# Masked self attention: the biased, half-masked keys written by ScalarE instead of VectorE

## The diff under test

With biases, ScalarE writes the four key tiles right behind the queries, as activations with a scale and a bias per partition: the scale is the half mask, and the bias is the key bias times the half mask, made once at the start by two small VectorE instructions. VectorE's step for the keys is left out there. The function's second use, without biases, keeps its keys on VectorE.

```diff
-            bqs, ones_row = sb("bqs", [P, KC]), sb("ones_row", [1, P])
+            bqs, bkh, ones_row = sb("bqs", [P, KC]), sb("bkh", [P, KC, 2]), sb("ones_row", [1, P])
...
                     m.then_inc(q_in, 1)
+                    if biases:
+                        for c in range(KC):
+                            for e in range(2):
+                                m = nc.scalar.activation(kM[:, c, e, :], ps_qk[:, 1, c, :], ACT.Identity, bias=bkh[:, c, e:e + 1],
+                                                         scale=g["half"][:, e:e + 1])
+                        m.then_inc(k_in, 1)
...
                     nc.vector.tensor_scalar(bqs[:], bqk[:, 0, :], float(HD) ** -0.5, None, ALU.mult)
+                    for e in range(2):
+                        nc.vector.tensor_scalar(bkh[:, :, e], bqk[:, 1, :], g["half"][:, e:e + 1], None, ALU.mult)
...
-                            if biases:
-                                m = nc.vector.tensor_scalar(kM[:, c, e, :], ps_qk[:, 1, c, :], bqk[:, 1, c:c + 1],
-                                                            g["half"][:, e:e + 1], ALU.add, ALU.mult)
-                            else:
-                                m = nc.vector.tensor_scalar(kM[:, c, e, :], ps_qk[:, 1, c, :],
-                                                            g["half"][:, e:e + 1], None, ALU.mult)
+                            m = nc.vector.tensor_scalar(kM[:, c, e, :], ps_qk[:, 1, c, :], g["half"][:, e:e + 1], None, ALU.mult)
...
-                    if has(1):
+                    if has(1) and not biases:
                         keys(k + 1)
...
-                keys(0)
+                if not biases:
+                    keys(0)
```

## The program it belongs to

```python
def proj(w, b):
    y = jnp.einsum('bsh,oh->bso', x, w) + b
    return y.reshape(bsz, seq_len, N_HEADS, HEAD_DIM).transpose(0, 2, 1, 3)
q = proj(wq, bq)
k = proj(wk, bk)
v = proj(wv, bv)
scores = jnp.einsum('bhqd,bhkd->bhqk', q, k) * scale
causal = jnp.tril(jnp.ones((seq_len, seq_len), dtype=bool))
scores = jnp.where(causal, scores, -jnp.inf)
attn = jax.nn.softmax(scores, axis=-1)
out = jnp.einsum('bhqk,bhkd->bhqd', attn, v)
out = out.transpose(0, 2, 1, 3).reshape(bsz, seq_len, hidden)
return jnp.einsum('bsh,oh->bso', out, wo) + bo
```

## Where the time went without the edit

| what | value |
|---|---|
| time, median of 3 runs (lowest, highest) | 2128.36 us (2124.32, 2128.82) |
| time of the profiled execution | 2127.22 us |
| its span | 2125.4 us |
| granted TensorE clock, mean of the span | 0.887 |
| VectorE busy, 53 to 106 us | 44.61 of 53.00 us |
| ScalarE busy, 53 to 106 us | 36.14 of 53.00 us |
| TensorE matmuls busy, 53 to 106 us | 41.56 of 53.00 us |
| VectorE, one key write (mean) | 403 ns |
| ScalarE, one query write (mean) | 410 ns |

### One profiled run, no edit

How to read it: one execution, slowest core, us unless ns; L and a number is a source line. 1 busy time by engine, 2 the same in 40 slices (tenths; PEclk the granted TensorE clock), 3 DMA queues, 4 the chain that set the end, 5 groups by cost and what they waited for, 6 DMA issues and landing times. The chain is left out here.

```text
span 2125.4 us, 29943 instructions
## 1 busy us (share of the span) xinstructions
PE 1676.0 (79%) x8294; PEld 1101.7 (52%) x8294; DVE 1227.1 (58%) x2782; ACT 895.8 (42%) x2804; POOL 701.1 (33%) x672
## 2 busy tenths in 40 slices
PE   5787778454455548877999999999999777999975
PEld 3555533152222336663666666666666644777643
DVE  3888579859766545544665666666665241232245
ACT  3656500142133127783554555545554311333311
POOL 0333167102343621114434343434443056000175
PEclk9989889656666869998999999999999878999988
DMA  3111800010111210020000000000010332333232
GB/s 99 41 41 45 330 0 0 0 36 16 39 56 59 76 34 13 12 107 13 8 6 5 7 7 5 5 7 7 5 47 0 124 104 104 97 102 106 91 99 87
DMA packets 68347, 108.56 MB, mean 51 GB/s; under 512 B 9819, under 2 KB 55515, under 8 KB 67547
## 3 DMA queue, kind: packets, MB, share of 16 engines
q1 hardware_dynamic: 58563, 83.26, 11.7%
q0 software_dynamic: 8704, 23.08, 3.5%
q10 hardware_dynamic: 1008, 1.31, 0.2%
HBM read 60.04 MB, written 41.29 MB: 48 GB/s over the span
## 5 line engine op out<-in xcount | busy, mean ns | idle before, releaser
L1631 ACT ACTIVATE x_prob<-x_s,x_nb,x_rs 128x256 f32<-128x256 f32 x256 | 142.7, 563 | 183.5 <-DVE x_nb L1740 183.2
L507 ACT ACTIVATE a_prob<-a_ps_s,a_nmax 128x128 f32<-128x128 f32 x512 | 181.4, 401 | 17.6 <-DVE a_nmax L598 17.5
L2240 POOL DMA_INDIRECT m_got<-moe_out,m_slot_u x64 | 62.0, 969 | 239.2 <-DMA moe_out<-m_ysb 211.6
L1798 POOL TENSOR_TENSOR x_qr<-x_own,x_other 128x512 f32<-128x512 f32 x64 | 81.0, 1266 | 160.8 <-DVE x_other L1683 135.7
L1541 PE MATMUL x_s<-x_kT,x_qT 128*128 128x256 f32 x512 | 132.4, 382 | 0.0
L1490 PE MATMUL x_F<-w_x_wq,x_xT 128*128 128x512 f32 x256 | 121.9, 599 | 7.0 <-ACT x_kT L1622 7.0
L1559 PE MATMUL x_o<-x_pT,x_v 128*128 128x512 f32 x256 | 122.3, 600 | 6.1 <-ACT x_pT L1639 6.1
L507 ACT ACTIVATION_READ_ACCUMULATOR a_prob<-a_ps_s,a_nmax 128x1 f32 x512 | 122.9, 240 | 0.0
L1965 PE MATMUL m_bank<-mxq,m_xT 128*128 128x352 f32 x256 | 96.5, 507 | 29.2 <-DVE m_hs L2158 28.7
L1567 PE MATMUL x_p<-w_x_wo,x_oT 128*128 128x256 f32 x512 | 113.2, 379 | 0.0
L2019 PE MATMUL m_bank<-w_ex_gu,m_xTt 128*128 x316 | 109.5, 469 | 0.1
(11 more groups left out here) (324 smaller groups left out, 4080.4 us busy)
## 6 DMA issues: line engine op xcount, KB each, us to landing
moe_in<-zero SPq DMA_DIRECT2D x20, 512.0 KB, 14.9
m_xs<-moe_in SPq DMA_DIRECT2D x79, 128.0 KB, 2.1
moe_out<-m_ysb SPq DMA_DIRECT2D x79, 128.0 KB, 1.7
a_wv<-in_L_ffn_mxw SPq DMA_DIRECT2D x12, 512.0 KB, 3.7
w_ex_gu<-in_L_ffn_expert_gu SPq DMA_DIRECT2D x1, 5632.0 KB
mx_out<-mx_ysb SPq DMA_DIRECT2D x10, 512.0 KB, 3.0
a_xs<-X SPq DMA_DIRECT2D x32, 128.0 KB, 3.1
w_ex_down<-in_L_ffn_expert_down SPq DMA_DIRECT2D x1, 2816.0 KB
```

The costliest lines, as they stand in the source:

```text
L507: m = nc.scalar.activation(prob[:, h, :], ps_s[:, bank, at, :], ACT.Exp, bias=nmax[:, bank, at:at + 1], accum_out=sums[u][:, h:h + 1])
L1631: m = nc.scalar.activation(prob[i % 2][:, e, :], ps_s[i % 2][:, e, :], ACT.Exp, bias=nb[:, h:h + 1], scale=rs[u][:, h:h + 1], accum_out=su ...
```

## Expected

VectorE's detour from queries to division bounds the quantised periods, a tie at 2.05 us; start terms of plus 1.0, 0.3 and 0.2 less 0.35 us were summed to about plus 1 us on 2128.36, giving 2129.0 us, between 2124 and 2133.5.

## Measured

New time over old: 1.0044, so close to no change.

The kernel became slower: 2135.75 us (median of 5 runs, 2134.92 to 2136.70) against 2127.05 us (median of 5 runs of the kernel before, 2123.01 to 2128.82). The ratio is 1.0044, with a 95% interval of 1.0030 to 1.0059. The profiled execution of the changed kernel took 2135.88 us.

The account below looks back on a forecast made before the run.

Parts of the forecast that it names:

- 0.255 us: ScalarE, query start to reciprocal copy: two activations take 0.51 us, so about 0.255 us each; six, keys included, take 1.53 us.
- the way from the queries to the division: Periods with quantisation: this detour counts, not VectorE's busy time; before, queries start at 208.61, division at 210.66.
- exactly as long as before, 2.05 us: Query start to division after the change: six activations 1.53 us, reciprocal copy 0.43, VectorE's start 0.09; a tie.
- The strongest way to a loss: ScalarE's per-partition-scale activations start 0.35 us apart, like the exponentials; division 0.4 us later in each of 14 periods, 2135 us.
- The terms of the forecast itself: Start of the pipeline: plus 1.0, 0.3 and 0.2 us, less 0.35 us; stated sum about plus 1 us on 2128.36.
- 5.6 us that this way counted for 14 periods: Division in the strongest way to a loss: 0.4 us later in each of 14 periods, 5.6 us more.
- 1.0 us for the first period, 0.3 us for the second: First periods, where row maxima stood 3.17 us for the scores: later exponentials add 1.0 us, then 0.3 us.
- a net 0.15 us: Start: two preparing instructions add 0.2 us; first keys, ready sooner at 4 x 0.255 against 1.37 us, take off 0.35.
- the delay of the exponentials disappears in slack: Last exponentials, mask and score matmuls move back 1.0 us; absorbed before VectorE reads the scores, except in the first periods.
- the 4.8 us of slack: Before the change, score matmuls ended at 214.82 and VectorE read them only at 219.61, some 4.8 us of slack.

## Afterwards

### Why the prediction was wrong

The stage runs in periods, one for each row of 128 tokens and counted from 0; the ten from period 3 on are called steady here. In each, VectorE takes the row maxima of the scores, these release ScalarE's exponentials and queries, and then comes VectorE's division.

The prediction gave 2129.0 us, between 2124 and 2133.5, and most likely no difference; measured were 2135.75 us, 0.44% above the 2127.05 us of the kernel before. The main cause is the price of one activation on ScalarE: a key activation, with scale and bias both given per partition, holds ScalarE for 0.343 us until its next instruction starts, and the prediction put 0.255 us there. With the same four activations and a constant scale, so that only the bias was per partition, they took 0.248 us each and the kernel took 2129.4 us, 6.4 us less.

That VectorE's busy time doesn't count, only the way from the queries to the division, was right. VectorE lost 20.6 us of work and the kernel got slower; VectorE now waits at the division for ScalarE's copy of the reciprocals, 31.8 us in all.

That this way would be exactly as long as before, 2.05 us, failed, and it was the step on which the forecast hung. The interval of 0.255 us was read off the queries, which have a constant scale and a per-partition bias, and carried over to the keys, which have both per partition. The way became 2.41 us, 4 x 0.09 us more, and ten steady periods took 154.88 us against 151.27, 3.61 us more. The mechanism itself held: with the constant scale the way was 2.05 us again and ten periods took 151.15 us. The Trainium skill, "ScalarE: Activation LUTs", section "What ACT_TABLE_LOAD costs", states this price: each per-partition pointer operand adds about 93 ns to an activation. These runs agree, 0.343 - 0.248 = 0.095 us for the scale.

The strongest way to a loss that the prediction named was this spacing, 0.35 us, with 2135 us as its time. The spacing came about, but that its time fits so well is luck. The exponentials, from which it took the 0.35 us, are no activations with a scale per partition: they start 0.343 us apart with a constant scale, a per-partition bias and a read of the accumulator behind each. The terms of the forecast itself add up to 1.15 us, which on 2128.36 us gives 2129.5 and not 2129.0 us; that changes nothing. Of the 5.6 us that this way counted for 14 periods, the ten steady ones account for 3.6 us, and the rest of the loss had another source.

That other source is the start. The prediction took 1.0 us for the first period, 0.3 us for the second and nothing for the third; periods 0, 1 and 2 cost 1.94, 1.75 and 2.25 us, after a first lead of 0.80 us where a net 0.15 us was counted. The failing step was to take a delay there as one that only adds or is absorbed. The last exponentials stand behind the keys and came 1.37 us later in ScalarE's queue, not 1.0. The mask matmuls for period 2 waited for them 0.49 us, where before they followed on other work without a wait; mask and scores ran at the lower clock, the scores in 2.09 us instead of 1.15, and VectorE stood 1.34 us for them. In period 2 the first exponentials then started 4.17 us behind the row maxima instead of 2.16, since ScalarE's copies ahead of them waited for TensorE. With the keys of the first three rows back on VectorE the row maxima of period 3 came at 68.3 us, as before the change (73.5 after it), and the kernel took 2131.8 us. With the keys behind the last exponentials they came at 67.0 us and the kernel took 2117.6 us.

That the delay of the exponentials disappears in slack in the steady periods was right for the kernel as it was changed, but of the 4.8 us of slack only 2.06 us were left in the period shown. When the reciprocal copy was put ahead of the keys, so that the division was released early, the delay did come back in some periods: late scores at the lower clock made ScalarE's next exponentials and queries late, the division came 6.09 us behind the row maxima in one period where it was 4.97 us in the one before, and the time was 2127.1 us.

What stays open: no run set TensorE's clock by itself, so the share of the start's loss that the low clock makes, beside the plain delay, is not measured. For period 2 two traces allow an estimate. With the constant scale its mask matmuls began at 51.61 us and its scores ended at 53.73 us, 2.12 us at the upper level; after the change it was 51.48 and 55.39 us, 3.91 us at the lower. The difference of 1.79 us is more than the 1.34 us that VectorE stood for these scores, so by this estimate the clock makes the whole of that wait, and with it most of the 1.75 us that period 1 lost. Why the clock fell in one run and not in the other is not shown.

### What to carry to other kernels

When work moves to an engine whose results another one waits for, price it by instructions of the same form, operands included: the interval of a neighbouring activation was a quarter too small. Then look at what stands behind the moved work in that engine's queue: here the same four activations cost 8.7 us ahead of the reciprocal copy and the last exponentials, next to nothing ahead of the exponentials alone, and when they stood behind both the kernel was 8.8 us faster than before. Take the first periods of a pipeline as a stage of their own, since slack that covers a delay in the steady periods need not be there yet.

### What the runs showed of the hardware

An activation of 128x128 with a per-partition bias and a constant scale let the next one start after 0.25 us, one with both per partition after 0.343 us; the lengths in the records, with a median of 526 ns for the keys with both operands and 437 ns with the constant scale, don't give these intervals directly, since successive activations overlap.

Exponentials of 128x128 with a constant scale and a per-partition bias, each followed by a read of the accumulator, started 0.343 us apart.

TensorE's granted clock fell in the first three periods, from 0.87, 0.98 and 1.00 to 0.75, 0.83 and 0.85. For period 1 mask and scores took 3.92 us at a granted clock of 0.50, behind a wait of 5.2 us; before the change they took 3.33 us at 0.59, behind 3.85 us. For period 2 they took 3.91 us at 0.50 behind a wait of 0.49 us, but 2.12 us at 1.00 behind a wait of 0.53 us when the scale was constant; 0.50 and 1.00 are the two levels, 1.2 and 2.4 GHz. So that wait doesn't tell the two apart. In the slow case the clock was at 1.00 until 50.7 us and at 0.50 from 50.8 us, while TensorE still finished the output's matmuls; it had begun these at 49.20 us behind a wait of 1.46 us, with the constant scale at 49.33 us behind 1.20 us. With the keys last the granted clock of periods 1 and 2 was 1.00, with waits of 0.53 us ahead of the mask and 0.45 us ahead of the scores.
